# A two-layer graph network in float32 on one core: gate logits and node rows by wide products that are turned, one ScalarE table, an earlier mask of block 0, values two tiles late

### What does this kernel compute?

```python
x = x + gnn0(layernorm(x), adj)        # relu([x, adj @ x] @ weight + bias)
x = x + mixer(layernorm(x))            # attention, below
x = x + gnn1(layernorm(x), adj)        # relu(adj @ (sum_k node_k * (h @ W2_k)) + node @ b), node = h @ W1
x = x + moe(layernorm(x))              # top-1 of 32 experts

# mixer: 4 heads of 32 columns, 4 experts (queries) per head, causal
sx  = einsum(x, hl_w) + hl_b;  pad = sx == 0
q, k, v = sx @ wq[n, e], sx @ wk[n], sx @ wv[n]
att = softmax(q @ k.T * 32**0.5 + causal)
qkv = where(pad, 0, att @ v)                          # [head, expert, row, 32]
out = qkv laid out as [head, row, 4 * 32]
gs  = softmax(out @ gate_w[n] + gate_b[n])            # gate logits: 4 per head, 16 per row
mixed = sum over experts of out * gs
hn  = layernorm(mixed + sx) * ln_g + ln_b
# then a small feed-forward net per head, a second layernorm, and a softmax over the heads
```

### What does the change do?

- The gate logits of a block come from 4 products of up to 512 columns with the gate weights held (16 rows out) in place of 16 products of 16 columns. ScalarE copies the 16 rows to memory, and TensorE turns them back by 4 transpositions. In the post stage two `z` products and the second feed-forward layer stand between the products and the turns.
- The node rows of a block are no longer multiplied a second time in the other orientation: the copied `nodeT` is turned by 4 transpositions, behind the first feed-forward layer.
- ScalarE loads one function table, with exponent and logarithm, at the start of attention.
- GpSimd masks block 0 once unit 25 has made its scores, not at the end of unit 26, with its own `kept` buffer.
- From the third tile after the last maxima on, the product with the values is made two tiles late, not one. Block 0's spreading, weighing and centring come one tile later.

```diff
@@ -524,15 +525,15 @@
                          self.o_scratch[b, :, n, 0:nt * P].rearrange("(e d) s -> d e s", d=HD)).then_inc(self.o_landed[b % 2], 16)
 
 
-    def mask(self, pool, held, b, nt, on):
+    def mask(self, pool, held, b, nt, on, kept):
         cols = slice(0, nt * P)
         held(self.o_landed[b % 2], 16 * NH * (b // 2 + 1))
         if b > 0:
             held(self.masked, b)
-        pool.tensor_scalar(self.kept[:, cols], self.sxT[:, b * BLK:b * BLK + nt * P], 0.0, 0.0, ALU.is_equal, ALU.is_equal)\
+        pool.tensor_scalar(kept[:, cols], self.sxT[:, b * BLK:b * BLK + nt * P], 0.0, 0.0, ALU.is_equal, ALU.is_equal)\
             .then_inc(self.kept_ready, 1)
         held(self.kept_ready, b + 1)
-        pool.tensor_tensor(on[:, :, cols], on[:, :, cols], self.kept[:, cols].unsqueeze(1).to_broadcast([P, NE, nt * P]),
+        pool.tensor_tensor(on[:, :, cols], on[:, :, cols], kept[:, cols].unsqueeze(1).to_broadcast([P, NE, nt * P]),
                            ALU.mult).then_inc(self.masked, 1)
 
     def share(self, pool, held, b, j):
@@ -560,6 +561,12 @@
             .then_inc(self.nz_ready, 1)
 
 
+    def copy_gates(self, act, held, b, nt, ps_gate):
+        held(self.gates_summed, b + 1)
+        if b > 0:
+            held(self.gates_turned, b)
+        act.copy(self.gateT[:, 0:nt * P], ps_gate[0:NH * NE, 0:nt * P]).then_inc(self.gates_copied, 1)
+
     def exponents(self, act, held, b, nt):
         held(self.gate_asked, b + 1)
         g = self.gate[:, 0:nt * NH, :]
@@ -595,7 +602,7 @@
         groups = nt * NH
         g, shape = self.gate[:, 0:groups, :], [P, groups, NE]
         gb = self.w["gate_b"].rearrange("p (n e) -> p n e", e=NE).unsqueeze(1).to_broadcast([P, nt, NH, NE])
-        held(self.gates_summed, b + 1)
+        held(self.gates_turned, b + 1)
         if b > 0:
             held(self.shares_ready, QT * b)
         link(dve.tensor_tensor(g.rearrange("p (t n) e -> p t n e", n=NH),
@@ -630,12 +637,17 @@
         held(self.masked, b + 1)
         if b > 0:
             held(self.weighed_ready, QT * b)
+        for e in range(NE):
+            last = pe.matmul(ps_gate[0:NH * NE, 0:nt * P], self.w["gate_w"][:, e * NH * NE:(e + 1) * NH * NE], on[:, e, 0:nt * P],
+                             start=(e == 0), stop=(e == NE - 1))
+        last.then_inc(self.gates_summed, 1)
+
+    def turn_gates(self, pe, held, b, nt, ps_gate):
+        held(self.gates_copied, b + 1)
         for j in range(nt):
-            to = ps_gate[:, j * NH * NE:(j + 1) * NH * NE]
-            for e in range(NE):
-                last = pe.matmul(to, on[:, e, j * P:(j + 1) * P], self.w["gate_w"][:, e * NH * NE:(e + 1) * NH * NE],
-                                 start=(e == 0), stop=(e == NE - 1))
-        last.then_inc(self.gates_summed, 1)
+            last = pe.transpose(ps_gate[:, j * NH * NE:(j + 1) * NH * NE], self.gateT[:, j * P:(j + 1) * P],
+                                self.w["ident"][0:NH * NE, 0:NH * NE])
+        last.then_inc(self.gates_turned, 1)
 
     def spread(self, pe, held, b, j, ps_gate):
         held(self.shares_ready, QT * b + j + 1)
@@ -730,6 +742,7 @@
 
         END = plan.first[UNITS - 1]
         on = nc.alloc_sbuf_tensor_at("a_first_o_in", [P, NE, BLK], F32, offset=first_q_at)
+        kept = nc.alloc_sbuf_tensor_at("a_first_kept", [P, BLK], F32, offset=first_q_at + 4 * NE * BLK)
         ps_gate, ps_cen, ps_var = ps_slot
 
         def scores_of(t):
@@ -827,13 +840,14 @@
 
             held(pack_landed, 16)
             held(post_landed, 16)
+            held(scores_ready, plan.score_end[plan.last(UNITS - QBUFS + 1)])
+            mixer.mask(pool, held, 0, QT, on, kept)
             held(scores_ready, plan.score_end[END - 1])
-            mixer.mask(pool, held, 0, QT, on)
             for j in range(QT):
                 mixer.share(pool, held, 0, j)
             for j in (0, 2):
                 mixer.add_half(pool, held, 0, j)
-            mixer.mask(pool, held, 1, QT, mixer.o_in[1])
+            mixer.mask(pool, held, 1, QT, mixer.o_in[1], mixer.kept)
             mixer.not_zero(pool, held, 0, QT, None)
 
         @block.scalar
@@ -890,13 +904,14 @@
                 act.copy(l_tile[:, 0:width], ps_l[:, 0:width]).then_inc(l_copied, 1)
 
             held(pack_landed, 16)
+            act.preload_act_table_set("natural_log_exp_and_others")
             for u in range(QBUFS):
                 queries(u)
             high_shift(0)
             for t, (parts, extra) in enumerate(plan.steps):
                 u = tiles[t][0]
                 exponents(t)
-                if u > 0 and t == plan.first[u]:
+                if u > 0 and t == plan.first[u] + (t > plan.all_taken + 2):
                     copy_outputs(u - 1)
                 for v in range(u):
                     if t == plan.last(v) + LAG + 1:
@@ -906,6 +921,8 @@
                         queries(which)
                     if kind == "turn":
                         high_shift(which)
+                if t == END:
+                    mixer.copy_gates(act, held, 0, QT, ps_gate)
                 if t == END + 1:
                     mixer.exponents(act, held, 0, QT)
                 if t == END + 8:
@@ -1022,7 +1039,7 @@
                     mixer.tops(dve, held, link, 0, QT, ps_gate)
                     mixer.totals(dve, held, link, 0, QT)
                 for j in range(QT):
-                    if t == END + 3 + j:
+                    if t == END + 4 + j:
                         mixer.weigh(dve, held, 0, j, ps_gate, on)
             add(TILES - 1)
             mixer.norm(dve, held, 0, QT, ps_cen)
@@ -1133,7 +1150,10 @@
                         for g in part:
                             for_max(g)
                     if first_half and t > 0:
-                        outputs(t - 1)
+                        if t < plan.all_taken + 2:
+                            outputs(t - 1)
+                        elif t > plan.all_taken + 2:
+                            outputs(t - 2)
                         if t - LAG in sums_done:
                             sums(sums_done.index(t - LAG))
                 for kind, which in extra:
@@ -1145,15 +1165,18 @@
                     held(post_landed, 16)
                     held(slot_free, len(plan.slots))
                     mixer.gate_products(pe, held, 0, QT, ps_gate, on)
+                if t == END + 1:
+                    mixer.turn_gates(pe, held, 0, QT, ps_gate)
                 for j in range(QT):
-                    if t == END + 2 + j:
+                    if t == END + 3 + j:
                         mixer.spread(pe, held, 0, j, ps_gate)
-                if t == END + 6:
+                if t == END + 2:
                     mixer.centre_sx(pe, held, 0, QT, ps_cen)
-                if t == END + 7:
+                if t == END + 8:
                     mixer.centre(pe, held, 0, QT, ps_cen)
                 if t == END + 9:
                     mixer.variances(pe, held, 0, QT, ps_var)
+            outputs(TILES - 2)
             outputs(TILES - 1)
             for k, done in enumerate(sums_done):
                 if done + LAG >= TILES:
@@ -1231,7 +1254,7 @@
             held(pack_landed, 16)
             for mix, ffn, zsum, ahead in steps():
                 if ahead:
-                    mixer.mask(pool, held, *ahead, on[ahead[0] % 2])
+                    mixer.mask(pool, held, *ahead, on[ahead[0] % 2], mixer.kept)
                 if mix:
                     for j in range(mix[1]):
                         mixer.share(pool, held, mix[0], j)
@@ -1325,8 +1348,10 @@
                 if ffn:
                     relu(*ffn)
                 if mix:
+                    mixer.copy_gates(act, held, *mix, ps_gate)
+                scale_z(zsum, 0)
+                if mix:
                     mixer.exponents(act, held, *mix)
-                scale_z(zsum, 0)
                 scale_z(zsum, 2)
                 if ffn:
                     ffn_squares(*ffn)
@@ -1536,11 +1561,13 @@
                 held(update_read, b + 1)
                 pe.matmul(ps_two[0:NODE_K, 0:width], w["node_w"], hT[b % 2][:, 0:width], start=True, stop=True)\
                     .then_inc(nodeT_summed, 1)
+
+            def turn_nodes(b, nt):
+                held(nodeT_ready, b + 1)
                 held(fgate_asked, b + 1)
                 for j in range(nt):
-                    at = NODES + j * NODE_K
-                    last = pe.matmul(ps_small[:, at:at + NODE_K], hT[b % 2][:, j * P:(j + 1) * P], w["node_w"],
-                                     start=True, stop=True)
+                    last = pe.transpose(ps_small[:, NODES + j * NODE_K:NODES + (j + 1) * NODE_K],
+                                        nodeT[:, b * BLK + j * P:b * BLK + (j + 1) * P], w["ident"][0:NODE_K, 0:NODE_K])
                 last.then_inc(node_summed, 1)
 
             def z_products(zsum, first, last):
@@ -1563,11 +1590,16 @@
                     graph_inputs(*zsum)
                 if ffn:
```

(12 more changed lines are left out.)

### Where does the old version spend its time?

One profiled execution on the slowest core, in us unless ns is written; L12 is line 12 of the kernel. 1 busy time (PEld: TensorE's weight loads), 2 busy tenths in 40 slices (PEclk: granted clock), 3 DMA queues, 4 the chain that ended last, 5 costly groups with the idle time before them and its releaser, 6 DMA issues. The chain is left out here.

```text
span 2343.9 us, 29154 instructions
## 1 busy us (share of the span) xinstructions
PE 2172.6 (93%) x10838; PEld 1083.2 (46%) x10838; DVE 1330.2 (57%) x2463; ACT 1043.2 (45%) x2035; POOL 1244.7 (53%) x481
## 2 busy tenths in 40 slices
PE   7998769999999999999999999999878998999998
PEld 3545334444444444444444445444434543455555
DVE  4222458777777777777767767655334555122232
ACT  0222225555555566666556656565443445111111
POOL 2000015668688889888898988876434654000000
PEclk9999579999999999999999999999877899899998
DMA  7662211110100000000000000000033000434320
GB/s 279 224 222 77 80 33 50 34 34 23 34 19 19 20 19 15 6 13 19 12 15 15 1 19 11 19 4 24 19 115 95 19 10 1 174 126 165 133 66 7
DMA packets 44811, 133.06 MB, mean 57 GB/s; under 512 B 8312, under 2 KB 21784, under 8 KB 38232
## 3 DMA queue, kind: packets, MB, share of 16 engines
q1 hardware_dynamic: 44296, 130.80, 16.9%
q10 hardware_dynamic: 384, 0.52, 0.1%
HBM read 101.87 MB, written 8.98 MB: 47 GB/s over the span
## 5 line engine op out<-in xcount | busy, mean ns | idle before, releaser
L946 DVE TENSOR_REDUCE a_tops<-ap_slot 128x1 f32<-128x512 f32 (+3 forms) x1428 | 891.3, 672 | 373.7 <-PE ap_slot L1064 264.2
L875 ACT ACTIVATE a_probs<-ap_score 128x512 f32<-128x512 f32 x1404 | 775.4, 596 | 626.9 <-PE ap_score L1084 578.4
L1064 PE MATMUL ap_slot<-kst,a_qst 96*128 96x512 f32 (+3 forms) x1568 | 601.7, 408 | 52.1 <-DVE a_tops L946 25.8
L1084 PE MATMUL ap_score<-a_qst,kst 98*128 98x512 f32 x1404 | 628.6, 455 | 8.5 <-DMA a_qst<-shift_scratch 5.1
L820 POOL TENSOR_TENSOR a_pair_sum<-a_probs 128x2048 f32<-128x2048 f32 (+3 forms) x139 | 464.5, 3342 | 255.5 <-ACT a_probs L875 254.0
L825 POOL TENSOR_TENSOR a_pair_sum<-a_pair_sum,a_probs 128x2048 f32<-128x2048 f32 (+1 forms) x142 | 571.6, 4025 | 38.3 <-ACT a_probs L875 19.3
L1084 PEld LDWEIGHTS ap_score<-a_qst,kst 98*128 98x128 f32 x1404 | 268.3, 193 | 359.9 <-issue 315.4
L1098 PE MATMUL ap_o<-a_probs,vals 128*32 128x512 f32 (+3 forms) x3520 | 403.8, 531 | 7.1 <-ACT a_probs L875 6.3
L1064 PEld LDWEIGHTS ap_slot<-kst,a_qst 96*128 96x128 f32 x1568 | 303.7, 198 | 140.3 <-DVE a_tops L946 81.2
L1828 PE MATMUL mp_near<-moe_adj,z 128*128 128x512 f32 (+1 forms) x364 | 172.5, 592 | 0.0
L269 PE MATMUL gp_near<-g_adj,xn 128*128 128x512 f32 (+1 forms) x364 | 157.2, 586 | 16.1 <-DVE xn L170 16.1
(11 more groups left out here) (203 smaller groups left out, 1681.6 us busy)
## 6 DMA issues: line engine op xcount, KB each, us to landing
g_adj<-adj_main SPq DMA_DIRECT2D x12, 1792.0 KB, 6.8
moe_adj<-adj_main SPq DMA_DIRECT2D x12, 1792.0 KB, 6.8
g_adj<-adj_main SPq DMA_DIRECT2D x12, 1536.0 KB, 6.2
moe_adj<-adj_main SPq DMA_DIRECT2D x12, 1536.0 KB, 6.5
a_qst<-a_q_high SPq DMA_DIRECT2D x184, 64.0 KB, 2.0
a_qst<-a_q_low SPq DMA_DIRECT2D x96, 64.0 KB, 2.0
o_scratch<-a_o_tile SPq DMA_DIRECT2D x24, 256.0 KB, 2.4
x_o_in<-o_scratch SPq DMA_DIRECT2D x20, 256.0 KB, 5.5
```

What stands on the lines that cost most here:

```text
L875: act.activation(probs[t % PROBS][:, :, j * P:(j + 1) * P], ps_score[k % 3][:].rearrange("p (e s) -> p e s", e=NE), ACT.Exp).then_inc(prob ...
L946: dve.tensor_reduce(to, at, X, ALU.max).then_inc(slot_free, 1)
L1064: last = pe.matmul(to[:, i * keys:(i + 1) * keys], qst[u % QBUFS][0:3 * HD, e + i, j * P:(j + 1) * P], kst[0:3 * HD, n, (b if diagonal els ...
L1084: last = pe.matmul(to, kst[0:ROWS, n, key_tile * P:(key_tile + 1) * P], qst[u % QBUFS][0:ROWS, :, j * P:(j + 1) * P], start=True, stop=Tru ...
```

### What were the times without the change?

| what | value |
|---|---|
| time, median of 3 (lowest to highest) | 2350.72 us (2350.45 to 2350.92) |
| profiled execution: its own time, its span | 2345.84 us, 2343.9 us |
| busy over the span: TensorE, VectorE, ScalarE, GpSimd | 2172.6, 1330.2, 1043.2, 1244.7 us |
| 1600 to 1750 us (end of attention): TensorE busy, mean granted clock | 123.57 us, 0.87 of full |
| 1850 to 1900 us (post): TensorE, VectorE, ScalarE, GpSimd busy | 48.20, 25.80, 20.72, 33.56 us |
| `pp_z` products, L1557 on TensorE: records, busy | 208 (104 products of 512 columns), 115.4 us |
| one `p_zprod` update, L1437 on VectorE | 341 ns |

### What was expected?

TensorE was taken to bound the end of attention and the post stage, so its idle time and own work count: 11.7 - 1 + 4.6 + 3.8 - 3.9 = 15.2 us less, giving 2336 us, between 2325 and 2347.

### Faster or slower?

New time over old: 0.9865, so faster.

The changed kernel took 2315.45 us (2309.55 to 2323.23, four runs) against 2350.59 us for the kernel before. The ratio is 0.9865, with a 95% interval from 0.9821 to 0.991. Timed again beside the kernel before on one chip, it took 2311.61 us against 2349.09: 0.9849 (0.982 to 0.9879), 35.5 us less at a time of 2350 (the two medians lie 37.5 us apart).

A forecast was written before the change was run, and what follows sets the result against it.

The forecast's parts named there:

- the price of TensorE's products: Post stage: 88 small gate products cost 29.3 us, 5.3 a full block; 512-column products priced at 1.0, turns about 0.15.
- Gate logits: Post stage: four 512-column products and four turns make 4.6 us for 5.3, 0.7 less in 6.5 blocks, 4.6 in all.
- Node rows: Post stage: node rows go from 7.8 us to 26 turns, about 4.0, so 3.8 us less.
- New waits in the post stage: VectorE's gate work comes about 3.8 us later; TensorE was to wait 0.7 us more a block, 3.9 in all.
- Waits at the end of attention: Mask 4.5 us, value products about 4.5, table loads about 2.7: 11.7 less, minus about 1 for ScalarE awaiting turned logits.
- Stages that the diff does not touch: First and last stage: the forecast's sum has no term for them.
- The strongest way to the other side: All 3.8 us shows in six post steps (23 us), value and table waits only move: 2361 us; slower 0.07.

### Why was the prediction wrong?

The prediction gave 2336 us, 15.2 us less. The way was right and the size was not: 35.5 us by the ratio of 0.9849, interval 28 to 42. The step that failed is the price of TensorE's products: it was taken from group means as if it were fixed, and the granted clock behind it was put at nothing. At the end of attention and in the post stage TensorE's busy time fell by 20.1 us in the profiles; work accounts for about 1.6 of them, and the other 18.5, by difference, are products that ran at a higher clock.

**The main cause.** Runs of narrow products (16 columns each) cost TensorE its clock, for themselves and for the products behind them, and the wide ones do not. In the kernel before, the runs of 16-column products of three post steps in a row (from 1817, 1854 and 1892 us) each brought the granted clock to the lower level, though TensorE was busy in all of it. The two runs before those began at the lower level, took 6.85 us each and were at it to their end; wide products in their places took 4.75 and 3.61 us, and the clock was at 1.00 by the end of each. The last block's half run kept the clock at 1.00. In the steady steps the wide products have no fall with them. With the wide products put into the post stage alone the kernel took 21 us less (0.9909, interval 0.988 to 0.9938), and the post stage 245.4 us for 256.9. Two kernels made the logits of each post step once more, for about 20 us of work at the full clock in either: with additional narrow products the changed kernel was back at the time of the kernel before (0.9997), with additional wide ones it stayed at 0.9938 of it, on the same chip.

Point by point:

- *Gate logits: 5.3 us a block become 4.6, so 0.7 us of work saved.* This step failed. The 5.3 us were a mean over stretches at either clock. At the full clock the 16 narrow products of block 0 took 3.64 us in the kernel with only the end of attention changed, and four wide ones with their turns take 3.61 + 0.41. By work alone the change loses 0.4 us a block. All the gain of this part is clock, partly in its own products, partly in unchanged ones: `z` products 115.4 to 109.7 us, second layer 9.6 to 6.2.
- *Node rows: 3.8 us less.* Nearly right: 7.8 us became 2.8. In a step at the full clock it is 1.06 us for 8 records and 0.41 for 4 turns, 0.65 a block or 4.2 us in 6.5 blocks; the rest is clock.
- *New waits in the post stage: 0.7 us a block, 3.9 in all.* This step failed too: the total was near by luck. What was foreseen, `z` products waiting longer for VectorE in each step, did not happen; they wait 8.4 us as before. Instead TensorE waits 5.7 us once for the shares (1.4 before), at the start of the stage, where a step has no `z` products to fill with. The clock also fell in that wait and stayed at the lower level from about 1732 to 1759 us (17 us in all in the changed kernel's second profile), a price that the prediction did not have either.
- Together, for the post stage: in the kernel with the post stage alone changed, TensorE was idle 3.5 us more and busy 15.0 us less, so the stage is 11.5 us shorter. Work at the full clock gives 6.5 x 0.65 for the node rows less 5.5 x 0.4 for the logits, 2.0 us, so about 13 us are clock, by difference.
- *Waits at the end of attention: 11.7 us, less 1 for a new one.* Nearly right. The mask's 4.5 us went, the value products' wait, over the whole end of attention, went from 5.6 us to 2.2, the score products' from 3.4 to 1.0: 10.3 us. The 1 us set against it, ScalarE waiting for logits turned in the same tile, did not show as such: no score product waits more than 0.3 us. But small new waits elsewhere, for weighed rows and for a sum of pairs, leave 8.8 us less idle time in all. The one table and the values two tiles late were not tried apart; what each brings is read from its wait.
- *The rest of attention's end.* It is 15.6 us shorter, so 6.8 us more than idle time. The narrow products of block 0 came just behind the 4.5 us wait, and the 16 us from their start had a mean clock of 0.59. The clock fell in the wait, and behind narrow products it was back only from 1693 us on, 13 us after their start. Without the wait, narrow, the mean was 0.89; with the wait, wide, 0.89, and the clock was back after 4 us; with neither 1.00. So each fix alone gets most of it, and the changes of attention's end alone already gain 15.1 us. With the mask late again and all else changed, the stretch took 226.3 us for 221.2.
- *Stages that the diff does not touch count zero.* The first stage was 6.9 us shorter in the profile. It took 237.3 to 247.5 us over eight profiles, and it runs ahead of anything changed; I take it for chance of the clock, but that is not shown: only the changed kernel was profiled twice, and its two profiles agree (237.5 and 238.3). The last stage took 347.5 and 347.7 us in the two kernels with narrow products alone in the post stage, 341.7 to 342.7 in the four with wide products alone, and 344.8 and 344.9 in the two with additional products of either kind. The mean clock of the three groups was 0.94, 0.96 and 0.95. So some 5 us there go with how the stage before it runs, through the clock, but not with narrow or wide as such, and what decides it stays open.

So of some 30 us in the stretches from attention's end on, 8.8 are idle time at the end of attention, some 18.5 the clock in the changed stretches, 1.6 work and 5.6 the last stage, less 4.3 us of new idle time in the post stage. The strongest way to the other side, 3.8 us of new waiting in each post step, did not happen. The range failed because it had no room for the clock, though the profile of the kernel before had it: a mean of 0.87 from 1600 to 1750 us and of 0.89 in the post stage, and 512-column products at 651 and 901 ns in some groups and 592 in others.

The Trainium skill, "TensorE: Matmul & The Clock Gate", Part 1 (The HAM clock gate), says that the clock gate follows how busy the array has been of late and that activity releases it. The trace agrees in the 4.5 us idle wait, in which the clock fell; it adds that the clock also fell with 4.00 of 4.00 us busy, in and behind runs of narrow products.

### What carries over to other kernels?

Before a term is sized from a group's mean, compare that mean with the shortest time of the same shape: if 512-column products show 592 ns in one group and 651 or 901 in another, the mean has the clock in it, and what brings the clock down is worth finding. Look at the granted clock in short windows around each run of narrow products and each idle wait; a run of narrow products directly behind a wait cost more clock here (6.6 us of full clock within 16 us) than both apart (1.8 each). Judge a change from narrow to wide by the products behind it too.

### What did the hardware show that was not expected?

- Narrow products at the full clock are no slower than wide ones with turns: 3.64 us for 16 products of 16 columns, 4.02 for four of 512 and four turns. The loss is the clock, in the run and behind it.
- A wait and a narrow run add more than their sum in lost clock: 0.59 over 16 us together, 0.89 each alone. The wait brings the clock down; wide products had it back within 4 us, and with narrow ones it took 13.
- The same first stage took 237.3 to 247.5 us in eight profiles of seven kernels, and a last stage of the same instructions 341.7 to 347.7. A difference of a few microseconds between two profiles has to be read stage by stage.
